# Two-layer group-norm convolution in channel blocks: loading x chunk by chunk, and interleaving the second layer's first two units

## The chip, the cores and the metric

The kernel runs on the 8 cores of one Trainium2 chip. Each core takes one of the 8 images and works alone; nothing is exchanged. The metric is the device time of one launch in microseconds (us), which is that of the slowest core, as the median of several runs.

## What is computed

```python
def _gn(v, G=32, eps=1e-5):               # v: (8, 64, 128, 512)
    g = v.reshape(B_, H_, W_, G, C_ // G)
    m = jnp.mean(g, axis=(1, 2, 4), keepdims=True)
    s = jnp.var(g, axis=(1, 2, 4), keepdims=True)
    return ((g - m) / jnp.sqrt(s + eps)).reshape(v.shape)

x = x + jnp.tanh(jnp.einsum('btsd,do->btso', _gn(x), L0_conv_W) + L0_conv_b)
x = x + jnp.tanh(jnp.einsum('btsd,do->btso', _gn(x), L1_conv_W) + L1_conv_b)
```

Everything is float32. The normalization of a layer needs the mean and variance over all 8192 tokens of an image for each group of 16 channels, so no matmul on a channel can begin before that channel has been seen on all tokens.

## The kernel before

**Tiles.** An image lies in SBUF as `ring[P, KT, CHUNKS, CHUNK]`: 4 channel tiles k of 128 channels on the partitions, 16 chunks of 512 tokens. A block (one channel tile of one chunk) is 256 KB. A unit u is one chunk in one layer: 0 to 15 are layer 0, 16 to 31 (`CHUNKS` to `UNITS - 1`) layer 1. An item (u, k) is one channel tile of one unit. It costs TensorE 12 matmuls, three for each of the 4 output tiles o: operands are split in a high and a low part, `x_hi`, `x_lo`, `w_hi`, `w_lo`, and hi·lo, lo·hi and hi·hi are summed. That is 128 items and 1536 matmuls.

**Order of TensorE.** `plan_matmuls()` writes it out. In layer 0 the items of the first 8 units go in the hand-made order `EARLY_ITEMS`, channel tile by channel tile as these arrive: (0,0), (1,0), (2,0), (3,0), (4,0), (3,1), (4,1), (5,0), (5,1), (6,0), (6,1), (5,2), (6,2), (7,0), (7,1), (7,2), (6,3), (7,3), and then the remaining channel tiles of units 5 to 0. Units 14 and 15 go output by output (o outermost), all others unit by unit. PSUM holds two halves of 4 banks, and a unit takes one half. An unfinished unit's sums are taken out of its banks by ScalarE (`keep_part`) and merged later by VectorE.

**What an item waits for.** The high part x_hi is made by ScalarE (L400), or for the items in `POOL_HIGHS` by GpSimd (L319); VectorE makes x_lo from it (L599). Both need the channel tile's mean. The weights are scaled by 1/sqrt(var + eps): GpSimd makes `rstd` (`invert`, L307), ScalarE `w_hi` (`split_w`, L390), VectorE `w_lo` (`low_w`, L590). A high part goes into a slot that its earlier user must have left: 4 slots for the first 26 items, then 8.

**Statistics.** Of a channel tile in layer 0, ScalarE sums chunks 1 to 6 in two passes (`sum_input`, L382), and VectorE counts the ten others (`input_stats`, L523), then joins both (`summed_part`) and turns them into group moments (`normalization`, L557 to L582). In layer 1 VectorE counts every finished tile (`sum_stats`, L531) once tanh (L419) and the residual add (GpSimd L312 for units 12 to 15) are done.

**Queues.** Each engine runs its program in order. All loads are issued by SyncE on one queue in program order: for each k the 16 chunks of x in seven pieces (`PIECES`, of 1, 6, 3, 2, 2, 1 and 1 chunks), each with a semaphore of its own, and the layer-0 weights W of that channel tile. For k = 0, 1, 2 W goes ahead of the last three pieces, for k = 3 behind all of them. Before its first real matmul TensorE runs 15 warming matmuls (L352).

Of the kernel before, what the change touches and what calls it, by code (L numbers as in the profile page):

```python
# [19 lines left out]
KT = CHANNELS // P  # L20
# [38 lines left out]
PIECES = [1, 6, 3, 2, 2, 1, 1]  # L59
# [6 lines left out]
def plan_matmuls():  # L66

    steps = [(u, k, o) for u, k in EARLY_ITEMS for o in range(KT)]
    for u in range(EARLY, UNITS):
        if u == CHUNKS - 2:
            steps += [(v, k, o) for o in range(KT) for v in (u, u + 1) for k in range(KT)]
        elif u == UNITS - 1:
            steps += [(u, k, o) for o in range(KT) for k in range(KT)]
        elif u != CHUNKS - 1:
            steps += [(u, k, o) for k in range(KT) for o in range(KT)]
    return steps  # L80


def preact_conv_stack(nc, x, w, b, out):
# [13 lines left out]
    with ExitStack() as ctx:  # L97
# [48 lines left out]
        x_come = [[sem(f"x_come{k}_{i}") for i in range(len(PIECES))] for k in range(KT)]  # L146
# [32 lines left out]

        def piece_of(c):  # L180

            return next(i for i in range(len(PIECES)) if c < sum(PIECES[:i + 1]))

# [81 lines left out]
        def _(sp):  # L265
            def load_x(k, pieces):
                for i in pieces:
                    c, n = sum(PIECES[:i]), PIECES[i]
                    sp.dma_start(ring[:, k, c:c + n], x[k, c:c + n].rearrange("c p t -> p c t"))\  # L269
                        .then_inc(x_come[k][i], 16)  # L270
# [7 lines left out]
            for k in range(KT):  # L278

                before = len(PIECES) - 3 if k < KT - 1 else len(PIECES)  # L280
                load_x(k, range(before))
                load_w(0, k)
                load_x(k, range(before, len(PIECES)))
# [16 lines left out]
        def _(pool):  # L300
# [13 lines left out]
            def high(u, k):  # L314

                pool.wait_ge(mean_ready, k + 1)
                if slot_free(u, k):
                    pool.wait_ge(*slot_free(u, k))
                pool.tensor_scalar(x_hi(slots[u, k]), ring[:, k, u], moments[:, k, 0, 0:1], None, ALU.add)\  # L319
                    .then_inc(pool_hi_ready, 1)  # L320
# [6 lines left out]
            invert(0, 1)  # L327
            high(5, 1)
            high(6, 0)
            high(6, 1)  # L330
            invert(0, 2)
            high(7, 0)
# [37 lines left out]
        def _(act):  # L370
            def sum_input(k, i):
# [4 lines left out]
                if i == 0:  # L376
                    act.wait_ge(centre_ready, k + 1)
                    act.wait_ge(x_come[k][piece_of(SUMMED.start)], 16)
# [115 lines left out]
            for o in range(KT):  # L494
                squash(CHUNKS - 2, o)
                squash(CHUNKS - 1, o)
                if o == KT - 1:
                    high(CHUNKS, KT - 2)
                if o:
                    split_w(1, o - 1)  # L500
                if o == KT - 2:
                    high(CHUNKS, 0)
                    high(CHUNKS, 1)
            high(CHUNKS, KT - 1)
            split_w(1, KT - 1)
            for k in range(KT):
                high(CHUNKS + 1, k)
# [10 lines left out]
        def _(dve):  # L518
            def input_stats(k, n):

                c = COUNTED[n]
                dve.wait_ge(x_come[k][piece_of(c)], 16)
# [164 lines left out]
            whole_input(3, 1)  # L687
            lows((7, 1), (7, 2))
# [41 lines left out]
            for o in range(KT):  # L730
                sum_stats(CHUNKS - 2, o)
                if o:
                    low_w(1, o - 1)
                sum_stats(CHUNKS - 1, o)
                made = len(COUNTED) * KT + (CHUNKS - 2) * KT + 2 * (o + 1)
                normalization(1, o, made, [] if o < KT - 1 else [(), [(low, CHUNKS, 2)]])
                if o == KT - 2:
                    low(CHUNKS, 0)
                    low(CHUNKS, 1)
            low_w(1, KT - 1)  # L740
            low(CHUNKS, KT - 1)
            low_all(CHUNKS + 1)
# [30 lines left out]
```

## Time and profile before

| | us |
|---|---|
| median of 3 runs | 386.27 (386.09 to 404.46) |
| the profiled execution, its own time | 388.41 |
| its span on the slowest core (core 7) | 386.6 |
| spans of the eight cores | 382.5 to 386.6 |
| TensorE busy on core 7 | 357.1 (92% of the span) |
| VectorE, ScalarE, GpSimd busy | 261.2, 206.0, 67.4 |

The device time is the slowest core's span and 1.8 us around it. The profile records the start of each instruction, its duration, and what an engine waited for; a matmul's end is modelled, so neighbouring matmuls overlap in it, and their pace is read from their starts.

### The profile page before, as it was taken

Reading aid. Unit: us, or ns where it says so; the run is one execution under the profiler, and the core shown is the slowest. Engines: PE = TensorE matmul, PEld = TensorE weight load, DVE = VectorE, ACT = ScalarE, POOL = GpSimd, SP = SyncE. Lnnn points to the kernel's source line nnn. Section 1 sums busy time; section 2 is a strip of 40 time slices with the busy share of each in tenths; the row PEclk is TensorE's granted clock in tenths of the full one; section 3 lists DMA queues with packets and bytes.
Section 4 is the critical chain, followed back from the end, with each engine's and each line's share of the span. In section 5 each row is a group of like instructions: output and inputs, shape, how many; then the busy total and the mean of one; then the engine's idle time right before and its main releaser. Section 6 shows DMA issues by size and latency. Waiting matters only on the chain.

```text
span 386.6 us, 4294 instructions; the slowest of 8 cores (382.5 to 386.6 us)
## 1 busy us (share of the span) xinstructions
PE 357.1 (92%) x1551; PEld 292.6 (76%) x1551; DVE 261.2 (68%) x466; ACT 206.0 (53%) x304; POOL 67.4 (17%) x55
## 2 busy tenths in 40 slices
PE   0089998999999999999998999999999999999996
PEld 0067776788888888888886788888888888888884
DVE  1398898599999999997489864445455544445432
ACT  0759876466577454543534954444545454445432
POOL 0042533000006970013754000000000000000000
PEclk9999999899999999999999999999999999999999
DMA  7999995100000000000000022222211222222223
GB/s 170 324 298 307 331 308 191 29 0 0 3 0 1 2 0 2 0 2 0 2 0 0 2 108 110 108 108 110 104 64 62 99 108 110 108 108 110 108 106 112
DMA packets 18453, 35.94 MB, mean 93 GB/s; under 512 B 1024, under 2 KB 1024, under 8 KB 18432
## 3 DMA queue, kind: packets, MB, share of 16 engines
q1 hardware_dynamic: 18432, 35.66, 27.7%
q8 instruction: 13, 0.21, 0.2%
q14 instruction: 8, 0.07, 0.0%
HBM read 18.88 MB, written 16.78 MB: 92 GB/s over the span
## 4 chain that ended last, share of the span: by engine, by line
PE 73%; SPq 12%; DVE 5%; DMA 4%; POOL 3%; issue 2%; ACT 1%; POOLq 0%; ACTq 0%
PE acc L365 24%; PE acc L366 24%; PE acc L367 24%; SPq L269 11%; DMA ring<-x 4%; POOL ring L312 2%; SPq L276 1%; DVE w_lo L590 1%; DVE input_stats L523 1%; DVE per_channel L557 1%; POOL rstd L307 1%; DVE sum_stats L531 1%; ACT w_hi L390 0%; DVE x_parts L599 0%; DVE group_stats L565 0%
## 5 line engine op out<-in xcount | busy, mean ns | idle before, releaser
L365 PE MATMUL acc<-x_parts,w_lo 128*128 128x512 f32 x512 | 200.8, 392 | 6.8 <-DVE x_parts L599 3.8
L366 PE MATMUL acc<-x_parts,w_hi 128*128 128x512 f32 x512 | 199.8, 390 | 0.0
L367 PE MATMUL acc<-x_parts,w_hi 128*128 128x512 f32 x512 | 199.8, 390 | 0.0
L599 DVE SCALAR_TENSOR_TENSOR x_parts<-ring,moments,x_parts 128x512 fp32r<-128x512 f32 x128 | 101.0, 809 | 80.2 <-ACT x_parts L400 79.7
L400 ACT ACTIVATE x_parts<-ring,moments 128x512 fp32r<-128x512 f32 x118 | 83.3, 721 | 125.7 <-PE acc L367 106.6
L365 PEld LDWEIGHTS acc<-x_parts,w_lo 128*128 128x128 f32 x512 | 96.4, 188 | 30.0 <-DVE x_parts L599 8.7
L367 PEld LDWEIGHTS acc<-x_parts,w_hi 128*128 128x128 f32 x512 | 96.5, 189 | 20.4
L366 PEld LDWEIGHTS acc<-x_parts,w_hi 128*128 128x128 f32 x512 | 96.5, 189 | 19.6
L606 DVE TENSOR_TENSOR ring<-ring,acc 128x512 f32<-128x512 f32 x88 | 56.9, 680 | 15.6 <-ACT acc L419 15.6
L419 ACT ACTIVATE acc<-acc,bias 128x512 f32<-128x512 f32 x88 | 57.4, 656 | 16.5 <-PE acc L367 15.8
L531 DVE BATCH_NORM_STATS2 sum_stats<-ring 128x6 f32<-128x512 f32 x64 | 40.5, 676 | 4.0 <-POOL ring L312 4.0
L523 DVE BATCH_NORM_STATS2 input_stats<-ring 128x6 f32<-128x512 f32 x40 | 25.7, 684 | 17.9 <-DMA ring<-x 17.9
L312 POOL TENSOR_TENSOR ring<-ring,th 128x512 f32<-128x512 f32 x20 | 27.8, 1416 | 39.7 <-ACT th L419 39.7
L382 ACT ACTIVATE unused_terms<-ring,centre 128x3072 uint8<-128x3072 f32 x8 | 22.9, 2860 | 2.0 <-issue 1.9
L352 PE MATMUL acc<-x_parts 128*128 128x512 f32 x15 | 5.1, 504 | 18.9 <-ACT x_parts L445 18.9
L319 POOL TENSOR_SCALAR x_parts<-ring,moments 128x512 fp32r<-128x512 f32 x10 | 17.3, 1730 | 15.1 <-PE acc L367 15.1
L352 PEld LDWEIGHTS acc<-x_parts 128*128 128x128 f32 x15 | 3.8, 259 | 19.7 <-ACT x_parts L445 18.9
L419 ACT ACTIVATE th<-acc,bias 128x512 f32<-128x512 f32 x16 | 10.5, 688 | 9.1 <-PE acc L367 9.0
L312 POOL TENSOR_TENSOR ring<-ring,more_sums 128x512 f32<-128x512 f32 x4 | 5.5, 1410 | 50.6 <-PE acc L367 50.6
L307 POOL TENSOR_TENSOR rstd<-var_eps,power 128x1 f32<-128x1 f32 x8 | 5.3, 666 | 40.9 <-DVE var_eps L582 40.9
L312 POOL TENSOR_TENSOR ring<-ring,early_sums 128x512 f32<-128x512 f32 x8 | 11.4, 1454 | 0.0
L590 DVE SCALAR_TENSOR_TENSOR w_lo<-w_raw,rstd,w_hi 128x128 fp32r<-128x128 f32 (+1 forms) x16 | 9.2, 606 | 2.6 <-ACT w_hi L390 2.4
(37 smaller groups left out, 77.7 us busy)
## 6 DMA issues: line engine op xcount, KB each, us to landing
out<-ring SPq DMA_DIRECT2D x15, 1024.0 KB, 4.3
ring<-x SPq DMA_DIRECT2D x4, 1536.0 KB, 17.3
ring<-x SPq DMA_DIRECT2D x8, 512.0 KB, 14.7
ring<-x SPq DMA_DIRECT2D x12, 256.0 KB, 13.0
ring<-x SPq DMA_DIRECT2D x4, 768.0 KB, 18.3
w_raw<-w SPq DMA_DIRECT2D x8, 256.0 KB, 11.5
out<-ring SPq DMA_DIRECT2D x4, 256.0 KB, 2.0
bias<-b SPq DMA_DIRECT2D x1, 4.0 KB, 11.3
```

The costliest lines, as they stand in the source:

```text
L269: sp.dma_start(ring[:, k, c:c + n], x[k, c:c + n].rearrange("c p t -> p c t"))\
L312: pool.tensor_tensor(ring[:, o, c], ring[:, o, c], th_of(u, o), ALU.add).then_inc(pool_added, 1)
L365: pe.matmul(bank, w_lo[l][:, k, cols], x_hi(s), start=opens(u, k), stop=False)
L366: pe.matmul(bank, w_hi[l][:, k, cols], x_lo(s), start=False, stop=False)
L367: pe.matmul(bank, w_hi[l][:, k, cols], x_hi(s), start=False, stop=closes(u, k)).then_inc(steps_done, 1)
L382: act.activation(terms, halves, (ACT.Identity, ACT.Square)[i], bias=centre[:, k, 0:1], scale=-1.0, accum_out=sums[:, k, i:i + 1]).then_inc ...
L400: act.activation(x_hi(slots[u, k]), ring[:, k, chunk_of(u)], ACT.Identity, bias=moments[:, k, 0, 0:1]).then_inc(hi_ready, 1)
L419: act.activation(th_of(u, o), sums_of, ACT.Tanh, bias=bias[:, tile(layer_of(u), o):tile(layer_of(u), o) + 1]).then_inc(tanh_done, 1)
L523: dve.bn_stats(stats[0][:, k, n * BN:(n + 1) * BN], ring[:, k, c]).then_inc(stats_ready, 1)
L531: dve.bn_stats(stats[1][:, o, c * BN:(c + 1) * BN], ring[:, o, c]).then_inc(stats_ready, 1)
L599: dve.scalar_tensor_tensor(x_lo(s), ring[:, k, chunk_of(u)], moments[:, k, 0, 0:1], x_hi(s).bitcast(F32), ALU.add, ALU.subtract).then_inc( ...
L606: dve.tensor_tensor(ring[:, o, c], ring[:, o, c], th_of(u, o), ALU.add).then_inc(added, 1)
```

## The change

- **Loads.** `PIECES` and `piece_of` are gone. Each chunk is a DMA of 256 KB with its own semaphore, and W of a channel tile is issued behind all 16 chunks for every k. ScalarE's `sum_input` waits for chunks 1 to 6 one by one, VectorE's `input_stats` for the chunk that it counts.
- **GpSimd's highs.** They wait for `w_lo` of a channel tile where they waited for its mean: (2,0) for that of k = 0, (5,1) for k = 1, (7,0) for k = 2.
- **Lows among the counts.** While VectorE counts channel tile 3 it makes the low parts of (7,1) and (7,2) after the sixth and the eighth count. They came behind the whole normalization.
- **Layer boundary.** Units 16 and 17 go together through the channel tiles: (16,0), (17,0), (16,1), (17,1) and so on. VectorE makes the lows of (16,0) and (17,0) ahead of the normalization of channel tile 2, those of (16,1) and (17,1) ahead of that of channel tile 3, and ScalarE's highs are moved to match.

```diff
-PIECES = [1, 6, 3, 2, 2, 1, 1]
...
+        elif u == CHUNKS:
+            steps += [(v, k, o) for k in range(KT) for v in (u, u + 1) for o in range(KT)]
...
-        elif u != CHUNKS - 1:
+        elif u not in (CHUNKS - 1, CHUNKS + 1):
...
+            def load_x(k):
+                for c in range(CHUNKS):
+                    sp.dma_start(ring[:, k, c], x[k, c]).then_inc(x_come[k][c], 16)
...
             for k in range(KT):
-
-                before = len(PIECES) - 3 if k < KT - 1 else len(PIECES)
-                load_x(k, range(before))
+                load_x(k)
                 load_w(0, k)
-                load_x(k, range(before, len(PIECES)))
...
             def high(u, k):
 
-                pool.wait_ge(mean_ready, k + 1)
+                pool.wait_ge(w_lo_ready, len(W_GOES) * (k + 1))
...
             invert(0, 1)
+            pool.wait_ge(w_lo_ready, len(W_GOES) * 2)
             high(5, 1)
...
             invert(0, 2)
+            pool.wait_ge(w_lo_ready, len(W_GOES) * 3)
             high(7, 0)
...
-                    act.wait_ge(x_come[k][piece_of(SUMMED.start)], 16)
+                    for c in SUMMED:
+                        act.wait_ge(x_come[k][c], 16)
...
                 squash(CHUNKS - 2, o)
+                if o == KT - 1:
+                    high(CHUNKS, 1)
                 squash(CHUNKS - 1, o)
                 if o == KT - 1:
-                    high(CHUNKS, KT - 2)
+                    high(CHUNKS + 1, 1)
                 if o:
                     split_w(1, o - 1)
                 if o == KT - 2:
                     high(CHUNKS, 0)
-                    high(CHUNKS, 1)
-            high(CHUNKS, KT - 1)
+                    high(CHUNKS + 1, 0)
+            highs((CHUNKS, 2), (CHUNKS + 1, 2))
             split_w(1, KT - 1)
-            for k in range(KT):
-                high(CHUNKS + 1, k)
+            highs((CHUNKS, 3), (CHUNKS + 1, 3))
...
             lows((6, 2), (7, 0))
-            whole_input(3, 1)
-            lows((7, 1), (7, 2))
+            for n in (1, 2, 3, 4, 5):
+                count_input(3, n)
+            low(7, 1)
+            for n in (6, 7):
+                count_input(3, n)
+            low(7, 2)
+            whole_input(3, 8)
...
             for o in range(KT):
+                if o == KT - 1:
+                    low(CHUNKS, 1)
                 sum_stats(CHUNKS - 2, o)
+                if o == KT - 1:
+                    low(CHUNKS + 1, 1)
                 if o:
                     low_w(1, o - 1)
-                sum_stats(CHUNKS - 1, o)
-                made = len(COUNTED) * KT + (CHUNKS - 2) * KT + 2 * (o + 1)
-                normalization(1, o, made, [] if o < KT - 1 else [(), [(low, CHUNKS, 2)]])
                 if o == KT - 2:
                     low(CHUNKS, 0)
-                    low(CHUNKS, 1)
+                sum_stats(CHUNKS - 1, o)
+                if o == KT - 2:
+                    low(CHUNKS + 1, 0)
+                made = len(COUNTED) * KT + (CHUNKS - 2) * KT + 2 * (o + 1)
+                normalization(1, o, made, [])
+            low(CHUNKS, 2)
             low_w(1, KT - 1)
-            low(CHUNKS, KT - 1)
-            low_all(CHUNKS + 1)
+            lows((CHUNKS + 1, 2), (CHUNKS, 3), (CHUNKS + 1, 3))
```

VectorE while channel tile 3 is counted, before: after the lows of (6,2) and (7,0) come seven counts, the joining with ScalarE's sums, and the normalization; the lows of (7,1), (7,2) and (6,3) are the last x3.

```order
L599 SCALAR_TENSOR_TENSOR x_parts0<-ring,moments,x_parts0 128x512 x2
L523 BN_STATS input_stats<-ring 128x6 x7
L541 TENSOR_SCALAR input_stats<-sums,centre 128x1
L543 SCALAR_TENSOR_TENSOR mean_sum<-sums 128x1
L523 BN_STATS input_stats<-ring 128x6
L547 TENSOR_TENSOR input_stats<-sums,mean_sum 128x1
L523 BN_STATS input_stats<-ring 128x6
L557 BN_AGGR per_channel<-input_stats 128x2
...
L582 TENSOR_TENSOR var_eps<-moments 128x1
L599 SCALAR_TENSOR_TENSOR x_parts0<-ring,moments,x_parts0 128x512 x3
```

The same place in the changed kernel (lows are L595 there, counts L519):

```order
L595 SCALAR_TENSOR_TENSOR x_parts0<-ring,moments,x_parts0 128x512 x2
L519 BN_STATS input_stats<-ring 128x6 x5
L595 SCALAR_TENSOR_TENSOR x_parts0<-ring,moments,x_parts0 128x512
L519 BN_STATS input_stats<-ring 128x6 x2
L595 SCALAR_TENSOR_TENSOR x_parts0<-ring,moments,x_parts0 128x512
L537 TENSOR_SCALAR input_stats<-sums,centre 128x1
...
L578 TENSOR_TENSOR var_eps<-moments 128x1
L595 SCALAR_TENSOR_TENSOR x_parts0<-ring,moments,x_parts0 128x512
```

Two lows moved from behind the normalization to between the counts.

VectorE at the layer boundary, before: w_lo of channel tile 1, the last count of channel tile 2, its normalization, and then the lows of (16,0) and (16,1) as one x2.

```order
L590 SCALAR_TENSOR_TENSOR w_lo1<-w_raw,rstd,w_hi1 128x128
L590 SCALAR_TENSOR_TENSOR w_lo1<-w_raw,rstd,w_hi1 128x384
L531 BN_STATS sum_stats<-ring 128x6
L557 BN_AGGR per_channel<-sum_stats 128x2
...
L582 TENSOR_TENSOR var_eps<-moments 128x1
L599 SCALAR_TENSOR_TENSOR x_parts0<-ring,moments,x_parts0 128x512 x2
```

And after (w_lo is L586, counts are L527):

```order
L586 SCALAR_TENSOR_TENSOR w_lo1<-w_raw,rstd,w_hi1 128x128
L586 SCALAR_TENSOR_TENSOR w_lo1<-w_raw,rstd,w_hi1 128x384
L595 SCALAR_TENSOR_TENSOR x_parts0<-ring,moments,x_parts0 128x512
L527 BN_STATS sum_stats<-ring 128x6
L595 SCALAR_TENSOR_TENSOR x_parts0<-ring,moments,x_parts0 128x512
L553 BN_AGGR per_channel<-sum_stats 128x2
```

The low of (16,0) now stands ahead of the count and of the normalization, and that of (17,0) ahead of the normalization.

TensorE where item (16,0) ends, before: the next item writes the same half of PSUM (acc00 to acc03), being (16,1).

```order
L365 MATMUL acc03<-x_parts0,w_lo1 128x512
L366 MATMUL acc03<-x_parts0,w_hi1 128x512
L367 MATMUL acc03<-x_parts0,w_hi1 128x512
L365 MATMUL acc00<-x_parts0,w_lo1 128x512
L366 MATMUL acc00<-x_parts0,w_hi1 128x512
```

After:

```order
L359 MATMUL acc03<-x_parts0,w_lo1 128x512
L360 MATMUL acc03<-x_parts0,w_hi1 128x512
L361 MATMUL acc03<-x_parts0,w_hi1 128x512
L359 MATMUL acc10<-x_parts0,w_lo1 128x512
L360 MATMUL acc10<-x_parts0,w_hi1 128x512
```

The next item is (17,0), in the other half, so a channel tile of the weights serves two items before the next one is needed.

## Rows read from the trace of the kernel before

**Rows 1.** Spans and mean granted clock of single cores.

```profile
core 2: 386.3 us, clock 0.995
...
core 4: 384.7 us, clock 0.999
...
core 7: 386.6 us, clock 0.996
```

**Rows 2.** TensorE's timeline on core 7: start, duration, instruction, idle before and its releaser.

```profile
25.72 0.47 PE L365 MATMUL acc<-x_parts,w_lo 128*128 128x512 f32 x1 [1.79 <-DVE w_lo L590]
...
34.72 0.47 PE L365 MATMUL acc<-x_parts,w_lo 128*128 128x512 f32 x1 [0.59 <-ACT early_sums L407]
...
41.04 0.47 PE L365 MATMUL acc<-x_parts,w_lo 128*128 128x512 f32 x1 [0.59 <-DVE w_lo L590]
...
68.20 0.50 PE L365 MATMUL acc<-x_parts,w_lo 128*128 128x512 f32 x1 [1.81 <-DVE x_parts L599]
...
71.02 0.63 PE L365 MATMUL acc<-x_parts,w_lo 128*128 128x512 f32 x1
...
207.78 0.50 PE L365 MATMUL acc<-x_parts,w_lo 128*128 128x512 f32 x1 [1.65 <-DVE x_parts L599]
...
216.56 0.50 PE L365 MATMUL acc<-x_parts,w_lo 128*128 128x512 f32 x1 [0.31 <-DVE x_parts L599]
...
382.38 0.39 PE L367 MATMUL acc<-x_parts,w_hi 128*128 128x512 f32 x1
```

**Rows 3.** TensorE's timeline on core 4, at three of the same places.

```profile
67.91 0.50 PE L365 MATMUL acc<-x_parts,w_lo 128*128 128x512 f32 x1 [0.59 <-DVE x_parts L599]
...
205.83 0.50 PE L365 MATMUL acc<-x_parts,w_lo 128*128 128x512 f32 x1 [1.62 <-DVE x_parts L599]
...
214.60 0.50 PE L365 MATMUL acc<-x_parts,w_lo 128*128 128x512 f32 x1 [0.28 <-DVE x_parts L599]
```

**Rows 4.** VectorE's timeline on core 7, first channel tile.

```profile
13.57 3.06 DVE L523 BATCH_NORM_STATS2 input_stats<-ring 128x6 f32<-128x512 f32 x5 [8.55 <-DMA ring<-x]
18.60 1.29 DVE L523 BATCH_NORM_STATS2 input_stats<-ring 128x6 f32<-128x512 f32 x2 [1.97 <-DMA ring<-x]
...
24.14 1.18 DVE L599 SCALAR_TENSOR_TENSOR x_parts<-ring,moments,x_parts 128x512 fp32r<-128x512 f32 x1
```

**Rows 5.** ScalarE's timeline on core 7: the first sum over channel tile 1.

```profile
26.35 2.86 ACT L382 ACTIVATE unused_terms<-ring,centre 128x3072 uint8<-128x3072 f32 x1 [0.64 <-issue]
```

**Rows 6.** GpSimd's timeline on core 7: the high of (5,0), then rstd of channel tile 1.

```profile
37.89 1.57 POOL L319 TENSOR_SCALAR x_parts<-ring,moments 128x512 fp32r<-128x512 f32 x1 [7.47 <-PE acc L367]
39.42 0.58 POOL L307 TENSOR_TENSOR rstd<-var_eps,power 128x1 f32<-128x1 f32 x1
```

**Rows 7.** VectorE's timeline on core 7 around the counting of channel tile 3.

```profile
59.18 3.07 DVE L523 BATCH_NORM_STATS2 input_stats<-ring 128x6 f32<-128x512 f32 x5 [0.88 <-DMA ring<-x]
...
67.40 2.07 DVE L599 SCALAR_TENSOR_TENSOR x_parts<-ring,moments,x_parts 128x512 fp32r<-128x512 f32 x3
69.39 0.87 DVE L590 SCALAR_TENSOR_TENSOR w_lo<-w_raw,rstd,w_hi 128x128 fp32r<-128x128 f32 x2
```

**Rows 8.** VectorE's timeline on core 7 at the layer boundary.

```profile
202.83 1.41 DVE L590 SCALAR_TENSOR_TENSOR w_lo<-w_raw,rstd,w_hi 128x128 fp32r<-128x128 f32 x2 [0.55 <-ACT w_hi L390]
...
204.88 0.59 DVE L557 BATCH_NORM_AGGREGATE per_channel<-sum_stats 128x2 f32<-128x96 f32 x1
...
206.98 1.41 DVE L599 SCALAR_TENSOR_TENSOR x_parts<-ring,moments,x_parts 128x512 fp32r<-128x512 f32 x2
...
213.40 0.16 DVE L582 TENSOR_TENSOR var_eps<-moments 128x1 f32<-128x1 f32 x1
```

**Rows 9.** Core 7 by windows: per engine busy (instructions), granted clock, DMA share, GB/s.

```profile
38.00:44.00 6.00, 5.41 (x23) 3.92 (x22) 5.52 (x15) 3.95 (x5) 3.71 (x3) 1.00 1.02 363
44.00:50.00 6.00, 6.00 (x29) 4.94 (x28) 4.92 (x8) 6.00 (x9) 3.13 (x2) 1.00 0.96 272
```

**Rows 10.** SyncE's issues of x: duration in ns (min/median/max), first and last start.

```profile
L269 SPq DMA_DIRECT2D ring<-x x28: 383/1548/5672, 0.7 to 51.0; - x28
```

More of the change, by code:

```diff
@@ L144, in preact_conv_stack @@
         acc = [[ctx.enter_context(nc.psum_tensor(f"acc{h}{o}", [P, CHUNK], F32)) for o in range(KT)] for h in range(2)]
-        x_come = [[sem(f"x_come{k}_{i}") for i in range(len(PIECES))] for k in range(KT)]
+        x_come = [[sem(f"x_come{k}_{c}") for c in range(CHUNKS)] for k in range(KT)]
         w_come = [[sem(f"w_come{l}_{k}") for k in range(KT)] for l in range(LAYERS)]
@@ L178, in chunk_of @@
             return u % CHUNKS
-        def piece_of(c):
-            return next(i for i in range(len(PIECES)) if c < sum(PIECES[:i + 1]))
         pool_outputs = [output for output in outputs if output[0] in POOL_UNITS]
@@ L265, in _ @@
         def _(sp):
[L266 to L270, printed above, removed]
+            def load_x(k):
+                for c in range(CHUNKS):
+                    sp.dma_start(ring[:, k, c], x[k, c]).then_inc(x_come[k][c], 16)
             def load_w(l, k):
@@ L521, in input_stats @@
                 c = COUNTED[n]
-                dve.wait_ge(x_come[k][piece_of(c)], 16)
+                dve.wait_ge(x_come[k][c], 16)
                 dve.bn_stats(stats[0][:, k, n * BN:(n + 1) * BN], ring[:, k, c]).then_inc(stats_ready, 1)
```

## The prediction

> **What bounds the kernel now.** I read the list of spans first, then TensorE's timeline from both ends, then what the engine behind each of its waits was doing.
>
> TensorE has 1536 matmuls to run after its warming. From the restart at 216.56 us on core 7 (the 805th matmul, since 67 items of 12 stand ahead of it) to the last at 382.38 are 731 steps in 165.8 us, 0.227 us each [rows 2]. All of them at that pace are 348.4 us, so nothing that other engines do matters except where it starts TensorE late or stops it. On core 7 the first starts at 25.72 and the last at 382.38, which is 356.7 us, so 8.3 to 8.7 us go in stops. The reader should see them in the idle figures: 0.59 at item (3,0), 0.59 at (3,1), 1.81 at (7,1), 1.65 at (16,0), 0.31 at (16,3) [rows 2]. A stop costs more than its idle figure, as a matmul's modelled end lies 0.16 us behind the next start and the first steps after a stop are slower; I add 0.3 each. The rest is a stretch right behind the stop at (7,1) in which a matmul lasts 0.63 us instead of 0.39: eight steps at 0.43 us instead of 0.227, 1.6 us lost. That is TensorE at 1.2 GHz instead of 2.4 GHz, and it is why cores 2 and 7 have 0.995 and 0.996 of the clock and the longest spans, while core 4 has 0.999 and 384.7 us [rows 1].
>
> **Which core and which time.** The profiled execution took 388.41 us for a span of 386.6, so 1.8 us lie around the span. The median of the runs is 386.27, 2.1 below it. Core 4's span with the same 1.8 gives 386.5. I take it that the median is an execution without that slow stretch, with a core like core 4 as the slowest, and make the sum on core 4 as well as on core 7.
>
> **Lows among the counts (k = 3).** Item (7,1) waits for a low that stands behind the whole normalization of channel tile 3: on core 7 VectorE makes it from 67.40 on, and TensorE starts at 68.20 [rows 2, 7]. Its high part needs only channel tile 1 and was there long before. In the new order it comes right behind the five counts that ran from 59.18 to 62.25, so the low is there by 63.0 while TensorE wants it at 66.1. The stop at (7,1) goes whole: 1.81 + 0.3 = 2.1 us on core 7, 0.59 + 0.3 = 0.9 on core 4 [rows 2, 3]. Price: two lows of 0.7 us (2.07 us for three, [rows 7]) now lie ahead of the end of the counting, of which single landings give some back, so the normalization ends about 0.4 to 0.8 us later. The next item that needs it is (6,3), two items behind (7,1), wanted at 66.1 + 24 × 0.227 = 71.6. Its w_lo was ready at 69.39 + 0.87 = 70.3, behind three lows of which two have now been made earlier, so it comes at 70 to 70.8. About 1 us of cover is left; if it were gone, each further us would stop TensorE for a us.
>
> **The layer boundary.** Item (16,0) waits for its low, which VectorE makes at 206.98, behind the normalization of channel tile 2 that began at 204.88 [rows 8]; TensorE would have wanted it at 206.0. Now it stands right behind the w_lo that ends at 202.83 + 1.41 = 204.2, so it is ready at 204.9 and the stop goes: 1.65 + 0.3 on core 7, 1.62 + 0.3 on core 4 [rows 2, 3]. What is late next? The two lows, 1.4 us, push the normalization of channel tile 2 to about 206.3 to 208.5. GpSimd's rstd for it and, queued behind that on GpSimd, the add of (15,3) move along, and so do the last count and the normalization of channel tile 3, whose end goes from 213.56 [rows 8] to about 214.1. Before, three items (8.2 us) covered that and (16,3) stopped for 0.31 us (0.28 on core 4). Now six items do: TensorE starts at 206.0, wants (16,2) at 206.0 + 48 × 0.227 = 216.9, where the low is ready at 214.8, and the first w_lo of channel tile 3 at 222.3, where it is ready at 216. So this stop goes too, 0.6 us on both cores. Both PSUM halves are free by then, since the tanh of (15,3) ends near 206.9 and (17,0) starts at 208.7. The boundary gives 2.5 us on either core.
>
> **W behind x, and single chunks.** From chunk 7 on at 13.57 us (10 blocks) to the same chunk of channel tile 3 at 59.18 (61 blocks, W counted) a block of 256 KB takes 0.89 us [rows 4, 7]. The order of the stream changes only in that the last four chunks of k = 0, 1, 2 arrive one block earlier. The first count of the pair 12 and 13 was waited for at 18.60 after 1.97 us idle; arriving one block earlier and singly, I put the end of the first normalization 0.9 to 1.3 us earlier. GpSimd's new wait for w_lo keeps it off while VectorE makes the first low, which took 1.18 us beside GpSimd [rows 4] against 0.7 alone, some 0.4 more. TensorE would start at about 24.2 instead of 25.72.
>
> I count that start at nothing. The next stop, at (3,0), is released by ScalarE's keeping of unit 1's sums (early_sums in [rows 2]), which stands behind both sums over chunks 1 to 6 of channel tile 1. The first begins when chunk 6 has landed, at 26.35 [rows 5], and TensorE restarts at 34.72, 8.4 us later. Chunk 6 of k = 1 is the 24th block in both streams. Starting earlier makes this stop longer by the same amount. The next, (3,1), is tied to it: GpSimd's high of (5,0) waits for TensorE to leave (3,0), and the rstd of channel tile 1 stands behind it on GpSimd, at 39.42 [rows 6]. GpSimd waiting for w_lo may give 0.3 us there; for k = 1 and 2 the earlier last chunks wait for ScalarE's sums. GpSimd's later highs are wanted by TensorE 5 us after VectorE has made their lows.
>
> SyncE issues 36 more DMAs of x. The shortest issue took 0.38 us and 64 of them 25 to 30 us, beside a stream of 60 us [rows 10]; hidden. What a block costs when all are single is not in the trace: windows of the mixed stream range from 363 to 272 GB/s [rows 9], 0.72 to 0.96 us a block. I take 0.89, the mean, and keep both ends.
>
> The Trainium skill speaks against this part: its page "DMA: Bandwidth & Descriptors", section "Rules for kernel authors", asks for at least 1 MiB in one DMA for full bandwidth, and a chunk is a quarter of that. By that rule the stream would slow toward the low window; by the mean over the trace it would not change.
>
> **The sum.** Core 4: 384.7 − 0.9 − 1.9 − 0.6 = 381.3. Core 7: 386.6 − 2.1 − 1.6 (the slow stretch, which followed the stop that goes) − 2.0 − 0.6 = 380.3. Core 4 is the slowest; less 0.3 for w_lo and plus 1.8 around the span it is 382.8 us, against 386.5 by the same reckoning before, or 386.27 measured. That is 0.9% faster, and a measurement of this kernel can tell about 2% from no change.
>
> **Rivals.**
> - *The load gets faster.* At 0.78 us a block chunk 6 of k = 1 lands 2.5 us sooner. The stop at (3,0) then shrinks to nothing even from the earlier start, so the 1.5 us at the start and about 1.2 us at (3,0) come on top: 380.1 us. For it: windows at 363 GB/s. Against: the mean over 45 us, which has many single chunks in it.
> - *Small DMAs slow the load* (the side beyond no change). At 0.96 us a block all 68 blocks are 68 × 0.07 = 4.8 us late; less 1 us of cover, TensorE stops 3.8 us at (6,3), which takes in what (3,0) loses: 386.6 us. It decides from 0.90 us a block on, and the kernel is slower than before from 0.96.
> - *The slow stretch moves.* Starting 1.5 us earlier makes the stop at (3,0) about 2 us long, more than the 1.81 us ahead of the slow stretch on core 7. If TensorE falls to 1.2 GHz behind it, 1.6 us are lost on that core: 384.4. Against: 1.65 us at (16,0) had no such stretch behind it. The Trainium skill's page "TensorE: Matmul & The Clock Gate", section on rules, ties a drop to idle stretches; by that a longer stop is worse than its idle figure, and this rival is what it would make of the change.
> - *The boundary does not do what it says*: if the add of (15,3), behind rstd on GpSimd, came 3 us later, (16,2) would stop; gain 1.5 us smaller, 384.3.
>
> **Chances.** Forecast 0.47; faster load 0.22; slow stretch or a smaller gain at the boundary 0.17; slower load 0.10, of which 0.02 beyond 394; something that I don't see 0.04. The range 379.4 to 386.6 takes in the faster load, the moved stretch and the slower load to its break-even point. Faster by over 2% (under 378.5) needs the start and a load near 0.7 us a block: 0.06. Slower by over 2% needs 1.05 us a block: 0.02.
>
> **What would show it.** In the profile after: no idle at (7,1), (16,0) and (16,3); first real matmul near 24.2; a longer stop at (3,0), about 8.4 us behind the start of ScalarE's first sum over channel tile 1; the last landing of x near 64 us; no matmuls of 0.63 us near 70. The forecast is wrong if the sum over channel tile 1 begins over a us away from 26.3, or TensorE stops anew at (6,3) or (16,2).

## The result, and the profile after

The changed kernel takes 381.05 us (median of 5 runs, 380.67 to 402.3), the kernel before beside it 386.27 us (5 runs, 385.9 to 404.46). One execution of each had cores at a lower clock (402.3 and 404.46 us), and the ratio is taken from the others. The ratio is 0.985, with a 95% interval of 0.982 to 0.987. That is 5.2 us less; 3.5 were forecast. The time is inside the range given, and the change is smaller than 2%.

The profiled execution took 381.03 us for a span of 379.2, so again 1.8 us lie around it. The spans are shorter and lie closer together, and no core has less than 0.997 of the clock [against rows 1]:

```profile
core 2: 379.2 us, clock 0.999
...
core 4: 378.8 us, clock 0.997
...
core 7: 378.0 us, clock 1.000
```

What TensorE waits for on core 2, the slowest, as the summary of its waits has it (microseconds, times, longest). The first is that of the warming matmuls (L346) for their operand. Of the real matmuls (L359) two waits are left, and none is for a part of x (`x_parts`, the high and low of a chunk):

```profile
PE acc L346 <- ACT x_parts L440: 17.6, 1, 17.6
PE acc L359 <- DVE w_lo L586: 1.1, 1, 1.1
PE acc L359 <- ACT early_sums L402: 1.0, 1, 1.0
```

The same in TensorE's timeline on core 2 (start, duration, instruction, idle before). It answers to [rows 2]: the first real matmul, (3,0), (3,1), (7,1) at 65.14, (6,3) at 70.58, (16,0) at 201.14, (16,2) at 212.02, and the last matmul.

```profile
24.00 0.40 PE L359 MATMUL acc<-x_parts,w_lo 128*128 128x512 f32 x1
...
33.38 0.47 PE L359 MATMUL acc<-x_parts,w_lo 128*128 128x512 f32 x1 [1.02 <-ACT early_sums L402]
...
40.13 0.47 PE L359 MATMUL acc<-x_parts,w_lo 128*128 128x512 f32 x1 [1.06 <-DVE w_lo L586]
...
65.14 0.39 PE L359 MATMUL acc<-x_parts,w_lo 128*128 128x512 f32 x1
...
70.58 0.39 PE L359 MATMUL acc<-x_parts,w_lo 128*128 128x512 f32 x1
...
201.14 0.39 PE L359 MATMUL acc<-x_parts,w_lo 128*128 128x512 f32 x1
...
212.02 0.39 PE L359 MATMUL acc<-x_parts,w_lo 128*128 128x512 f32 x1
...
375.00 0.39 PE L361 MATMUL acc<-x_parts,w_hi 128*128 128x512 f32 x1
```

The stops at (7,1), (16,0) and (16,3) are gone, and no matmul lasts 0.63 us. The stops at (3,0) and (3,1) are as long as they were: over the eight cores TensorE idles 0.93 and 0.84 us there in the mean, where it idled 0.85 and 0.87 before. The longest is on core 4:

```profile
33.75 0.47 PE L359 MATMUL acc<-x_parts,w_lo 128*128 128x512 f32 x1 [1.78 <-ACT early_sums L402]
```

The other engines' timelines on core 2 say why. VectorE's, at the first normalization and low [against rows 4], around the counts of channel tile 3 [against rows 7] and at the layer boundary [against rows 8]:

```profile
19.32 0.44 DVE L553 BATCH_NORM_AGGREGATE per_channel<-input_stats 128x2 f32<-128x63 f32 x1
...
22.09 0.72 DVE L595 SCALAR_TENSOR_TENSOR x_parts<-ring,moments,x_parts 128x512 fp32r<-128x512 f32 x1
...
58.77 3.05 DVE L519 BATCH_NORM_STATS2 input_stats<-ring 128x6 f32<-128x512 f32 x5
61.74 0.73 DVE L595 SCALAR_TENSOR_TENSOR x_parts<-ring,moments,x_parts 128x512 fp32r<-128x512 f32 x1
...
69.11 1.05 DVE L586 SCALAR_TENSOR_TENSOR w_lo<-w_raw,rstd,w_hi 128x128 fp32r<-128x128 f32 x2
...
199.30 0.74 DVE L595 SCALAR_TENSOR_TENSOR x_parts<-ring,moments,x_parts 128x512 fp32r<-128x512 f32 x1
199.96 0.68 DVE L527 BATCH_NORM_STATS2 sum_stats<-ring 128x6 f32<-128x512 f32 x1
200.56 1.60 DVE L595 SCALAR_TENSOR_TENSOR x_parts<-ring,moments,x_parts 128x512 fp32r<-128x512 f32 x1
202.09 0.57 DVE L553 BATCH_NORM_AGGREGATE per_channel<-sum_stats 128x2 f32<-128x96 f32 x1
...
205.44 1.69 DVE L595 SCALAR_TENSOR_TENSOR x_parts<-ring,moments,x_parts 128x512 fp32r<-128x512 f32 x1
...
210.58 0.16 DVE L578 TENSOR_TENSOR var_eps<-moments 128x1 f32<-128x1 f32 x1
210.66 0.74 DVE L595 SCALAR_TENSOR_TENSOR x_parts<-ring,moments,x_parts 128x512 fp32r<-128x512 f32 x1
```

The first low takes 0.72 us instead of 1.18. The low of (7,1) is made at 61.74, right behind five counts, and the `w_lo` for (6,3) at 69.11. The low of (16,0) at 199.30 now stands ahead of the normalization at 202.09. Two of the lows at the boundary last 1.60 and 1.69 us, not 0.7: they run beside GpSimd's adds, as its timeline on core 2 has them:

```profile
200.32 1.29 POOL L304 TENSOR_TENSOR ring<-ring,th 128x512 f32<-128x512 f32 x1 [1.63 <-ACT th L414]
...
205.30 1.29 POOL L304 TENSOR_TENSOR ring<-ring,th 128x512 f32<-128x512 f32 x1
```

ScalarE's timeline on core 2, where the first sum over channel tile 1 runs [against rows 5]. It waits for chunk 6 to land and begins 1.3 us earlier than on core 7 before. TensorE's restart at 33.38 is 8.4 us behind it, as before:

```profile
25.02 2.86 ACT L377 ACTIVATE unused_terms<-ring,centre 128x3072 uint8<-128x3072 f32 x1 [1.36 <-DMA ring<-x]
...
32.63 2.08 ACT L402 ACTIVATE early_sums<-acc 128x512 f32<-128x512 f32 x4
```

GpSimd's timeline on core 2, the high of (5,0) and behind it rstd of channel tile 1 [against rows 6]. The `var_eps` that rstd needs is there from 37.2 on, and GpSimd is only free at 38.05:

```profile
36.52 1.57 POOL L311 TENSOR_SCALAR x_parts<-ring,moments 128x512 fp32r<-128x512 f32 x1 [7.54 <-PE acc L361]
38.05 1.05 POOL L299 TENSOR_TENSOR rstd<-var_eps,power 128x1 f32<-128x1 f32 x1
```

Last, SyncE's issues of x on core 2 (duration in ns, first and last start [against rows 10]), and the time from issue to landing:

```profile
L265 SPq DMA_DIRECT2D ring<-x x64: 377/564/2338, 0.7 to 50.9; - x64
...
DMA to landing us min/median/max: 2.8/11.7/13.9
```

The trace records each DMA's landing once for each of the 16 DMA engines, and a consumer can go on when the last has landed. That gives a table that the prediction did not have, means over the eight cores, in us (first / mean / last of the 16 engines):

| block | before | after |
|---|---|---|
| chunk 6 of k = 1 | 23.4 / 24.2 / 25.8 | 22.6 / 23.4 / 24.6 |
| chunk 6 of k = 2 | 37.1 / 38.4 / 41.3 | 37.3 / 38.1 / 39.5 |
| chunk 6 of k = 3 | 50.9 / 52.5 / 55.4 | 50.6 / 51.7 / 53.5 |
| chunk 15 of k = 3 | 58.0 / 59.7 / 62.7 | 59.0 / 59.9 / 61.7 |

At the end of the stream the mean engine is where it was, within 0.2 us, and only the last one moved. At chunk 6 of k = 1, which the sum waits for, all of them moved: the first and the mean engine by 0.8 us, the last by 1.2. So a narrower spread is a third of the gain there. Between 20 and 62 us the 16 engines' landings of one DMA lay 3.8 us apart on average before and 2.5 us after.

From that landing the way to the end is the same on every core. The first sum over channel tile 1 begins 0.07 us behind it before and 0.18 us after, and TensorE restarts at (3,0) 8.36 us behind the start of the sum, on all 16 cores of the two profiles. From (3,1) to the last matmul are 334.5 to 334.9 us after the change. In the mean of the cores the first real matmul went from 25.0 to 23.9, the restart at (3,0) from 34.3 to 33.2, and that at (3,1) from 40.8 to 39.7.

### The profile page after: what moved, and what is told of

Read it like the earlier page. It is cut to its first block, busy times and chain, and to the rows that moved or that the text cites. A ratio compares the mean times of both kernels' runs of the same rounds, so it can differ in the third digit from the quotient of the medians.

```text
span 379.2 us, 4341 instructions; the slowest of 8 cores (377.9 to 379.2 us)
## 1 busy us (share of the span) xinstructions
PE 355.6 (94%) x1551; PEld 292.9 (77%) x1551; DVE 263.5 (69%) x466; ACT 205.3 (54%) x304; POOL 67.8 (18%) x55
## 4 chain that ended last, share of the span: by engine, by line
PE 85%; SPq 7%; DMA 3%; ACT 2%; DVE 1%; issue 1%; ACTq 0%
PE acc L359 28%; PE acc L361 28%; PE acc L360 28%; SPq L265 6%; DMA ring<-x 3%; ACT unused_terms L377 1%; SPq L271 1%; ACT more_sums L402 1%; DVE input_stats L519 0%; DVE ring L602 0%; ACT acc L414 0%; DVE x_parts L595 0%; DVE per_channel L553 0%; DVE group_stats L561 0%; DVE group_moments L565 0%
## 5 line engine op out<-in xcount | busy, mean ns | idle before, releaser
L359 PE MATMUL acc<-x_parts,w_lo 128*128 128x512 f32 x512 | 199.5, 390 | 2.2 <-DVE w_lo L586 1.1
L595 DVE SCALAR_TENSOR_TENSOR x_parts<-ring,moments,x_parts 128x512 fp32r<-128x512 f32 x128 | 104.0, 829 | 74.3 <-ACT x_parts L395 70.4
L359 PEld LDWEIGHTS acc<-x_parts,w_lo 128*128 128x128 f32 x512 | 96.1, 188 | 23.3 <-issue 2.9
L527 DVE BATCH_NORM_STATS2 sum_stats<-ring 128x6 f32<-128x512 f32 x64 | 40.5, 676 | 4.0 <-POOL ring L304 4.0
L304 POOL TENSOR_TENSOR ring<-ring,th 128x512 f32<-128x512 f32 x20 | 27.6, 1408 | 39.7 <-ACT th L414 39.7
L519 DVE BATCH_NORM_STATS2 input_stats<-ring 128x6 f32<-128x512 f32 x40 | 25.7, 682 | 11.2 <-DMA ring<-x 11.2
L346 PE MATMUL acc<-x_parts 128*128 128x512 f32 x15 | 6.6, 630 | 17.6 <-ACT x_parts L440 17.6
L346 PEld LDWEIGHTS acc<-x_parts 128*128 128x128 f32 x15 | 4.8, 331 | 18.8 <-ACT x_parts L440 17.6
L385 ACT ACTIVATE w_hi<-w_raw,rstd 128x128 fp32r<-128x128 f32 (+1 forms) x16 | 7.3, 501 | 11.2 <-POOL rstd L299 11.2
## 6 DMA issues: line engine op xcount, KB each, us to landing
ring<-x SPq DMA_DIRECT2D x64, 256.0 KB, 11.7
```

The source lines that it names most:

```text
L304: pool.tensor_tensor(ring[:, o, c], ring[:, o, c], th_of(u, o), ALU.add).then_inc(pool_added, 1)
L359: pe.matmul(bank, w_lo[l][:, k, cols], x_hi(s), start=opens(u, k), stop=False)
L519: dve.bn_stats(stats[0][:, k, n * BN:(n + 1) * BN], ring[:, k, c]).then_inc(stats_ready, 1)
L527: dve.bn_stats(stats[1][:, o, c * BN:(c + 1) * BN], ring[:, o, c]).then_inc(stats_ready, 1)
L595: dve.scalar_tensor_tensor(x_lo(s), ring[:, k, chunk_of(u)], moments[:, k, 0, 0:1], x_hi(s).bitcast(F32), ALU.add, ALU.subtract).then_inc( ...
```

## The experiments

On the chips that ran these kernels most cores had a granted clock of about 0.925, some of them 1.00, so each kernel's cores are compared at equal clock: "full" is the mean span of cores at 0.99 or more, ".925" that of the others, ± one standard error with each core span counted as independent, n the count of core spans. In seven executions one die had 0.82 to 0.90 of the clock and took 407.5 to 433.1 us (one each of e1, e7 and e9, three of e10, one of the kernel before beside e5 to e8); those cores are left out of the means. On the chip of e5 to e8 no core ran at full clock, so what was expected there for full clock can only be compared at .925. The kernel before had full 383.3 ± 0.15, and .925 402.4 ± 0.1, beside runs 1 to 4 and 9 to 12, and .925 402.8 ± 0.08 beside runs 5 to 8. "Before" and "after" in a label are the two kernels of the case.

**e1_loads_only.** The kernel before with every chunk of x as a DMA of its own, and W behind x.

```
-PIECES = [1, 6, 3, 2, 2, 1, 1]
+PIECES = [1] * 16
...
-                before = len(PIECES) - 3 if k < KT - 1 else len(PIECES)
+                before = len(PIECES)
```

> The kernel before with the new loads alone (64 single chunks, W behind all 16, the waits to match). Position theory (the prediction's): chunk 6 of channel tile 1 is the 24th block in both streams, so it lands when it did, the earlier start is lost at (3,0) and (7,1) stays where it is: 386.0 to 386.3 us. Landing theory: a chunk inside a DMA of several chunks lands late because the 16 engines drift apart (one DMA's first and last landing are up to 5 us apart before, 3 us after the change), so single chunks land 1.2 to 1.9 us earlier in the middle of a channel tile and about 1 us earlier at its end; (7,1) hangs on the end of channel tile 3, so 385.0 to 385.4 us. In the profile: the first sum over channel tile 1 starts at about 26 us by the first theory, at about 24.8 by the second.

Full 382.4 ± 0.23 (n 6), .925 401.7 ± 0.08, median 404.48 against 404.79. So the loads alone are worth 0.9 ± 0.3 and 0.65 ± 0.13 us. Chunk 6 of k = 1 landed at 24.4 instead of 25.8 and the first sum over channel tile 1 began at 24.61 on the mean (24.0 to 25.1). A fixed place in the stream would have left both where they were. All cores of this profile ran at .925.

**e2_lows_only.** The kernel before with the lows of (7,1) and (7,2) among the counts.

```
-            whole_input(3, 1)
-            lows((7, 1), (7, 2))
+            for n in (1, 2, 3, 4, 5):
+                count_input(3, n)
+            low(7, 1)
+            for n in (6, 7):
+                count_input(3, n)
+            low(7, 2)
+            whole_input(3, 8)
```

> The kernel before with the lows of (7,1) and (7,2) among the counts alone. By the prediction's term the stop at (7,1) goes, 0.9 us on most cores and 2.1 us and a slow stretch of 1.6 us where that comes: 385.1 to 385.4 us, no core with a stop at (7,1) or (6,3). If the 1.8 us that the change gained beyond the forecast lie here: about 383.5 us.

Full 382.0 ± 0.23 (n 26), that is 1.3 less than before. At .925 it is 402.5 ± 0.12, no gain, and the median, which such cores set, is 405.14 against 404.79. TensorE's waits on core 6 (382.1 us, clock 1.000) have the two stops at the boundary (1.9 us in 2) and none at (7,1):

```profile
PE acc L365 <- DVE x_parts L599: 1.9, 2, 1.6
PE acc L365 <- DVE w_lo L590: 0.7, 2, 0.6
PE acc L365 <- ACT early_sums L407: 0.5, 1, 0.5
```

The stop goes whole, as forecast. Where matmuls run slower (below) TensorE comes to (7,1) later, there is no stop to take away, and so no gain: e3, which keeps the old order of the lows, idles 0.36 to 1.41 us at (7,1) on its four cores at full clock and 0 on its four at .925.

**e3_boundary_only.** The kernel before with the second layer's first two units together, and their highs and lows in the new order. The core of the edit:

```
+        elif u == CHUNKS:
+            steps += [(v, k, o) for k in range(KT) for v in (u, u + 1) for o in range(KT)]
```

> The kernel before with the layer boundary alone (units 16 and 17 together, highs and lows moved). By the prediction's term 2.5 us: 383.7 to 383.9 us, no stop from (16,0) to (17,3). If the gain beyond the forecast lies here: about 382 us. If the boundary stops anew at (16,2), whose cover in the changed kernel is 0.6 us: over 384.2.

Full 380.9 ± 0.23 (n 22), .925 399.8 ± 0.12, median 402.22: gains of 2.4 and 2.6 us against a term of 2.5. TensorE's waits on core 3 hold one wait for a low, the one at (7,1); the two for w_lo are the start and (3,1), as before:

```profile
PE acc L367 <- DVE w_lo L593: 2.9, 2, 2.3
PE acc L367 <- DVE x_parts L602: 1.0, 1, 1.0
```

**e4_all_but_loads.** The changed kernel with the seven old pieces and W at its old place.

```
+PIECES = [1, 6, 3, 2, 2, 1, 1]
...
-                load_x(k)
+                before = len(PIECES) - 3 if k < KT - 1 else len(PIECES)
+                load_x(k, range(before))
                 load_w(0, k)
+                load_x(k, range(before, len(PIECES)))
```

> The changed kernel with the old seven pieces and W ahead of the last three. Landing theory: all that the change gained beyond the forecast hangs on the loads, so this one comes to what lows and boundary give, 382.6 to 383.0 us, 1.6 to 1.9 above the changed kernel's 381.05. Position theory: the loads are worth 0.3 us, so 381.3 us, and the extra gain lies in the other parts.

Full 379.3 ± 0.21 (n 18), .925 400.0 ± 0.10, median 402.69. The changed kernel's cores have 378.4 ± 0.10 at full clock (n 38, its own comparison), so the loads are worth 0.96 ± 0.23 on top of the rest, about what they are alone, though the two kernels ran on different chips. The 1.6 to 1.9 us that were expected by the landing theory did not come, nor the 0.3 of the other. Here the sum over channel tile 1 begins at 25.24 and the engines' landings lie 3.3 us apart.

**e5_after_again.** The changed kernel as it is, beside the next three.

> The changed kernel again, beside the next three on one chip. Cores at the full clock had a mean span of 378.4 us in its five executions; here 378.2 to 378.6 us, if the chip plays no part.

.925 399.6 ± 0.10, median 402.11, ratio to before 0.992 (0.990 to 0.994). Two cores began the sum over channel tile 1 late (mean 25.45, highest 27.3): the landing of one chunk varies by more than a us between executions. The profiled execution was a long one: its cores have 400.1 us in the mean, and the engines' landings lay 3.3 us apart, with single chunks.

**e6_pieces_w_behind.** The old pieces, but W behind all of x.

```
+PIECES = [1, 6, 3, 2, 2, 1, 1]
...
+                before = len(PIECES)
```

> The changed kernel with the old seven pieces, W behind all of them. Landing theory: chunk 6 of channel tile 1 lands as late as in the old stream, the earlier end of channel tile 0 is lost at (3,0), so the mean span of cores at the full clock is that of the run with the old loads, 379.2 to 379.5 us, and the first sum over channel tile 1 starts at 25.8 us or later. If the place of W is what the loads gain: 378.3 to 378.5.

.925 400.1 ± 0.11, median 403.06, ratio 0.9938 (0.9918 to 0.9957); 0.54 ± 0.15 more than the run before it. Landings 3.3 us apart. The old pieces cost this much with W at its new place, so single chunks bring the gain, at least for the most part.

**e7_six_then_single.** Chunks 1 to 6 as one DMA of 1536 KB, all others single, W behind.

```
+PIECES = [1, 6] + [1] * 9
```

> The changed kernel with chunks 1 to 6 of a channel tile in one DMA and all others single. Landing theory, by which the wait of ScalarE for chunk 6 is what the stops at (3,0) and (6,1) hang on: 378.9 to 379.4 us as the mean of cores at the full clock, the first sum over channel tile 1 at 25.5 us or later. If it is the last chunks of a channel tile that count: 378.3 to 378.5.

.925 400.4 ± 0.11, median 403.36, ratio 0.9939 (0.992 to 0.9957); 0.78 ± 0.15 more than the changed kernel. The one DMA that the sums wait for is enough to lose the gain. Against e6 (0.24 ± 0.15) it is not told apart, so the DMA of six is most of what the pieces cost. But the profiles of this pair do not show the way: chunk 6 of k = 1 landed at 25.4 here and 25.3 in e5, landings lay 3.3 us apart in both, and both profiled executions have 400.1 us as the mean of their cores. The 0.78 us stands in all executions together. The landings differ clearly in before against e1 and after.

**e8_rstd_first** and **e10_rstd_first_again.** The changed kernel with rstd of channel tile 1 ahead of the high of (5,0) on GpSimd.

```
             high(4, 0)
-            high(5, 0)
             invert(0, 1)
+            high(5, 0)
```

> The changed kernel with GpSimd's rstd of channel tile 1 ahead of its high of (5,0). In the changed kernel VectorE has the variance at 37.2 us on the profiled core, GpSimd is in the high of (5,0) from 36.5 to 38.1 and makes rstd by 39.1; TensorE waits for w_lo at (3,1) for 1.1 us. With rstd first, w_lo comes about 0.9 us sooner: mean of cores at the full clock 377.4 to 377.8 us, time of the slowest about 380.2. If (3,1) then waits for its low or for ScalarE instead: 378.1 or more.

.925 399.1 ± 0.08 (n 32), median 401.6, ratio 0.990 (0.9881 to 0.9918). GpSimd's timeline on core 5 has rstd running 0.58 us as soon as var_eps is there, and TensorE's has item (3,1) at 40.82 without a stop:

```profile
37.55 0.58 POOL L299 TENSOR_TENSOR rstd<-var_eps,power 128x1 f32<-128x1 f32 x1 [6.99 <-DVE var_eps L578]
38.11 1.57 POOL L311 TENSOR_SCALAR x_parts<-ring,moments 128x512 fp32r<-128x512 f32 x1
...
40.82 0.43 PE L359 MATMUL acc<-x_parts,w_lo 128*128 128x512 f32 x1
```

So what ties (3,1) to (3,0) is GpSimd's order, as the prediction said: over the cores TensorE idles 0 to 0.03 us at (3,1), where it idled 0.15 to 0.63 in e5 on the same chip. The gain over e5 is 0.5 ± 0.13 us; 0.6 to 1.0 was expected at full clock. Once more, beside another run of the changed kernel:

> GpSimd's rstd of channel tile 1 ahead of its high of (5,0), again. On the last chip the cores were 0.5 us shorter in the mean than those of the changed kernel (399.1 against 399.6) and the time 0.5 us shorter. The same 0.4 to 0.9 us is expected here; if it was chance, 0 within 0.2.

.925 398.9 ± 0.08 (n 38) against 399.16 ± 0.07: 0.3 ± 0.1 less. At full clock 378.33 ± 0.14 (n 6) against 378.32 ± 0.14: nothing seen, with few cores. The 0.4 to 0.9 us expected is reached at neither clock. Medians 401.93 and 401.55. At .925 and by cores this version is ahead of both kernels; by medians that is not settled.

**e9_after_third.** The changed kernel, beside e10 to e12.

> The changed kernel a third time, beside the next three. 381.05 us where the cores run at the full clock, 402.1 where they are granted 0.92 of it, as in its earlier executions.

Full 378.3 ± 0.14 (n 10), .925 399.2 ± 0.07, median 401.55 against 404.74. Here both kernels ran on one chip: the change gains 5.1 ± 0.2 us at full clock and 3.2 ± 0.15 at .925.

**e11_pool_waits_mean.** The changed kernel, but GpSimd's highs wait for the mean of their channel tile and not for both halves of its `w_lo`.

```
-                pool.wait_ge(w_lo_ready, len(W_GOES) * (k + 1))
+                pool.wait_ge(mean_ready, k + 1)
```

> The changed kernel with GpSimd's highs waiting for the mean again, as before the change. By the prediction's term (0.4 us at the start, lost at (3,0), and 0.3 at (3,1)) the mean span of the cores rises by 0.2 to 0.4 us; VectorE's first low takes 1.18 us again and TensorE starts about 0.4 us later. Rival: that wait is where the gain beyond the forecast comes from, and the span rises by over 0.7 us. If it gains nothing: within 0.1.

Full 378.7 ± 0.20 (n 16), .925 399.1 ± 0.07, median 401.75. The new wait is worth 0.4 ± 0.25 us at full clock and nothing at .925; the 0.3 of the sum stands within that. Its way was only in part as expected: VectorE's first low took 1.18 us on four of the eight cores and 0.72 on the others, and TensorE did not start later than in e9 (23.7 against 24.0 in the mean).

**e12_nine_in_one.** Three DMAs for a channel tile: chunk 0, chunks 1 to 6, chunks 7 to 15 (2304 KB), W behind.

```
+PIECES = [1, 6, 9]
```

> The changed kernel with pieces of 1, 6 and 9 chunks and W behind: larger DMAs than before the change. Chunk 6 of channel tile 1 is the 24th block as ever. Landing theory: large DMAs let the 16 engines drift apart, so the first and the last landing of one DMA are 4 us or more apart in the mean and the first sum over channel tile 1 begins at 25.9 us or later in the mean of the cores. Position theory: the same 24.6 to 25.4 us as in the changed kernel. Its span rises in both, since the counts of chunks 7 to 15 all wait for the last of them.

Full 385.2 ± 0.4 (n 13, beside three cores at 0.989 with 384.1 to 385.3), .925 405.7 ± 0.15, median 408.57: slower than both kernels. The engines' landings of one DMA now lie 4.7 us apart (up to 8.9), and chunk 6 of k = 1 lands at 26.2 while the engines' mean is 24.5. The profile's table of DMA issues has the size of each and the median us to landing:

```profile
ring<-x SPq DMA_DIRECT2D x4, 2304.0 KB, 24.3
ring<-x SPq DMA_DIRECT2D x4, 1536.0 KB, 17.1
```

TensorE's timeline on core 6 has its first real matmul at 29.05, 5 us later than in the changed kernel, since the counts of chunks 7 to 15 begin only when the whole DMA of nine has landed. Behind that idle stretch of 4.00 us the matmuls last 0.63 us up to 34.31, the length that [rows 2] has at 1.2 GHz, and all eight cores show 7 to 14 matmuls of 0.55 us or more. So part of the loss is the clock:

```profile
29.05 0.77 PE L371 MATMUL acc<-x_parts,w_lo 128*128 128x512 f32 x1 [4.00 <-DVE w_lo L598]
29.61 0.63 PE L372 MATMUL acc<-x_parts,w_hi 128*128 128x512 f32 x1
```

As a test of the sum over channel tile 1 this run is spoiled: ScalarE began that sum at 29.41 on core 6 because the highs of channel tile 0 stood ahead of it, not because of chunk 6. The spread and the landing stand.

Chunk 6 of k = 1 by kernel, last of the 16 engines, mean of the cores: single chunks 24.6 (after), 24.4 (e1), 25.3 (e5), 24.4 (e8), 24.8 (e9), 24.5 (e10), 24.4 (e11); in a DMA of six 25.8 (before), 25.3 (e2), 24.9 (e3), 25.2 (e4), 25.4 (e6), 25.4 (e7), 26.2 (e12, in its own DMA of six). In the mean that is 24.6 against 25.3 without e12, and the two ranges overlap. The mean engine has 23.3 to 23.7 with single chunks and 23.9 to 24.2 in a DMA of six.

## Why the prediction was right, and where it was not

The profiled executions differ by 386.6 − 379.2 = 7.4 us in span, with the slow stretch on two cores before, and the medians by 5.2; the sum on core 4 was 382.8, 3.7 under its own reckoning of 386.5 and 3.5 under the measured 386.27.

- **Lows among the counts: right.** The low was ready at 61.74 + 0.73 = 62.5 (forecast 63.0), TensorE came at 65.14. The stop went whole on every core. In the mean over full-clock cores it is 1.3 ± 0.3 us (e2), between the 0.9 of core 4 and the 2.1 of core 7.
- **The cover at (6,3): right.** About 1 us was given. The low ahead of it ended at 69.2 and the first two `w_lo` at 69.11 + 1.05 = 70.2, and TensorE came at 70.58 without a stop, so 0.4 us to spare behind the second of them.
- **The slow stretch: gone, and it did not move.** No core of the profile after shows one, but the rival was close: it needed 1.81 us at (3,0), and core 4 idled 1.78 us there. The length of the idle alone does not decide. Before the change 1.81 and 1.82 us at (7,1) (cores 7 and 2) had matmuls of 0.63 us behind them, while 2.27 us ahead of the first real matmul on core 3 of e3 had none. That this rival stayed away is therefore partly luck. The Trainium skill's page "TensorE: Matmul & The Clock Gate" ties a drop to idle stretches; the trace agrees as far as it goes, for each such stretch here stands behind an idle one (1.81, 1.82 and, in e12, 4.00 us).
- **The boundary: right in size, wrong in one cover.** 2.4 and 2.6 us (e3) against 2.5, with no stop at (16,0), (16,2) or (16,3). The low of (16,0) was ready at 200.0, 1.1 us ahead of TensorE, as forecast (204.9 for 206.0). The cover at (16,2) was given as 216.9 − 214.8 = 2.1 us; it was 212.02 − (210.66 + 0.74) = 0.6 us. The lows at 200.56 and 205.44 took 1.60 and 1.69 us beside GpSimd's adds, where I had put 0.7 for each; together that is 1.9 us more, and it took 1.5 us of the cover. Another 0.6 us and this stop would have come back.
- **SyncE's issues: right.** 64 issues of 0.56 us in the median ran from 0.7 to 50.9, the last start as before [rows 10]. They hide.
- **The start: right in time, mis-sized in worth.** Forecast 24.2, on core 2 24.00; over all cores 25.0 to 23.9. The step that failed is "I count that start at nothing", with its reason "Chunk 6 of k = 1 is the 24th block in both streams". The rest of that chain held: the restart at (3,0) is 33.38 − 25.02 = 8.4 us behind the start of ScalarE's first sum, and (3,1) is tied to it by GpSimd's order (e8). But the same place in the stream did not mean the same landing. A consumer waits for the last of 16 engines, and in a DMA of 1536 KB that one landed the chunk 1.2 us later than among single chunks, and the mean engine 0.8 us later (before against after; 0.7 and 0.6 in the mean of all profiles). So the sum over channel tile 1 began at 24.81 instead of 25.9, mean over cores, and the stop at (3,0) did not grow as "Starting earlier makes this stop longer by the same amount" had it: both its ends moved by 1.1 us. The loads were worth 0.9 to 1.0 us at full clock (e1, e4) and 0.65 to 0.85 at .925 instead of nothing. The 0.3 in the sum was for GpSimd's wait, a separate edit, which gave 0.4 ± 0.25 (e11). By the bound that the prediction gave for being wrong ("over a us away from 26.3") this step is wrong.
- **Neither load rival was it.** The stream did not run at 0.78 us a block, nor at 0.96, nor at the 0.89 that I took. From chunk 6 of k = 0 (the mean engine at 10.0 before and 9.6 after) to chunk 15 of k = 3 (59.7 and 59.9) are 60 blocks, 0.83 and 0.84 us each. The last engine landed the last chunk at 62.7 and 61.7; I had forecast 64, 2.3 us too late. The Trainium skill's page "DMA: Bandwidth & Descriptors", section "Rules for kernel authors", asks for at least 1 MiB in one DMA for full bandwidth. This case differs: in a queue where some 14 DMAs wait (an estimate: 11.7 us from issue to landing at 0.84 us a block), 256 KB chunks landed no later in the mean, and with the largest the engines' landings lay farthest apart (e12, 2304 KB: 4.7 us). The measurement decides.

At full clock the parts are the boundary 2.4 (e3), the lows 1.3 (e2), the loads 0.9 (e1) and GpSimd's wait 0.4 (e11), each ± 0.3 or less. That is 5.0, where 5.1 ± 0.2 was measured with both kernels on one chip (e9) and 5.2 by the medians. At .925 they are 2.6, nothing, 0.65 and nothing, 3.2 in all, and 3.2 was measured. The prediction's sum had 2.5, 0.9, nothing and 0.3. What it lacked is the loads' 0.9 and 0.4 of the lows, whose stop is longer on most cores than on the core 4 that it was summed on.

**Still open.** Why the 16 engines drift apart, and why their mean too is later for a chunk in a DMA of six: the runs show both, not the cause. Landings were seen in one execution per run only, and those of e5 and e7 do not differ. Whether W's place gives anything of its own was not measured; e6 bounds it from one side only. The rstd-first order at full clock has too few cores.

## What to carry to other kernels

Price a load by when the last engine lands what its consumer waits for, not by its place in the stream: cut what is waited for in mid-stream into small DMAs, and read the landings of single engines before calling a start worthless. Look for a low, or any short ready instruction, that stands behind a long in-order chain it does not need; here the two places were worth 3.7 us at full clock. Before such an instruction is moved, price it by what runs beside it at its new place, as its duration can double there.

## What the runs showed of the hardware

**A third pace of TensorE.** Between the two levels of 1.2 and 2.4 GHz the runs show another. On the chips of the experiments a matmul step was 0.263 us in the first part of the kernel and 0.227 us later, with no idle between. The windows of core 0 of e5_after_again (length, busy time and instructions of PE, PEld, DVE, ACT, POOL, then granted clock, DMA share, GB/s) show the granted clock at 0.81 up to 160 us and at 1.00 from 220 on:

```profile
100.00:160.00 60.00, 60.00 (x230) 49.88 (x229) 53.10 (x74) 31.68 (x49) 24.02 (x16) 0.81 0.00 1
160.00:220.00 60.00, 60.00 (x249) 49.74 (x248) 42.57 (x79) 27.71 (x44) 19.24 (x17) 0.91 0.00 1
220.00:280.00 60.00, 60.00 (x267) 49.67 (x266) 40.77 (x75) 32.47 (x52) 4.50 (x4) 1.00 0.22 76
```

In the same core's timeline of TensorE a matmul lasts 0.43 us at 120 and 0.39 us at 300:

```profile
119.94 0.43 PE L361 MATMUL acc<-x_parts,w_hi 128*128 128x512 f32 x1
...
300.12 0.39 PE L361 MATMUL acc<-x_parts,w_hi 128*128 128x512 f32 x1
```

A kernel tuned at one pace has other stops at the other: the stop at (7,1), and with it the gain of e2, exists at full clock only. The kernel before lost about 19 us to this pace (402.4 to 383.3).

**VectorE beside GpSimd.** The low of a 128x512 chunk took 0.71 to 0.76 us alone. Beside GpSimd's high it took 0.72 to 1.20 us: in e11 the first low took 1.18 us on four cores, with 1.57 us for the high, and 0.72 on the other four, where the high took over 2 us. Beside GpSimd's add it took 0.8 to 1.84 us, with a median of 1.4.
